# Residual of seven slabs added feature by token, with rows from DRAM, and 28 more filler products

### What is the reference?

```python
h = relu(layernorm(x))                       # x: 4096 x 128
a = adj + eye(4096)
d = rsqrt(sum(a, axis=1))
x = x + (d[:, None] * a * d[None, :]) @ (h @ weight) + bias
h = relu(layernorm(x))
sens = exp(-(1 / adj - 1) ** 2 / 0.5)
x = x + where(adj < 1, sens, 0) @ (h @ W + B)
```

### What was edited?

For the seven slabs other than this core's own, the residual is formed feature by token. The tokens come turned (the same array that the prologue reads). Two rows over all tokens, the token mean and the root of the degree, are made per partition, transposed on VectorE in blocks of 32, stored to a DRAM tensor, and loaded back as rows broadcast to all partitions. VectorE computes (x - mean + centred bias) * root and adds it into the PSUM bank, ahead of the slab's last two groups of products. The identity's share is no longer part of the residual: GpSimd adds the identity matrix to the diagonal tiles of the cells (s, s). TensorE makes the token means with 32 one-column products at the end of each slab of the prologue. A residual buffer takes three cells instead of one, and one load of tokens and rows stands 8 loads before the end of the cells' queue. There are 8 unit products in front of the prologue and 20 in front of row 3's degree. The own slab keeps its old form.

```diff
@@ -59,6 +59,8 @@
...
 XT0 = BASE - N // CELL
+XB_END = XB0 + XB * XB_CELLS
+EARLY_ROOTS, EARLY_AT, ROOTS_LATE_AT = 5, 12, 5
 def last_group(slot):
...
@@ -76,8 +78,12 @@
...
 CONSTS_AT = 9
+ROWS_AT = 2
+XB_BEFORE = [8]
+TURN = 32
 ROW0_FROM = 1
-FILLERS = {5: 12}
+FILLERS = {3: 20, 5: 12}
+FIRST_FILLERS = 8
 PROJECT_LAG, LAYER1_LAG, RESIDUAL_LEAD = 2, 3, 1
...
@@ -429,6 +443,17 @@
...
             return col_sum[:, (first - 2) * W:(end - 2) * W]
+        def products_through(j, end):
+
+            places = [n for n, item in enumerate(x for x in work[:end] if x[0] == "cells") if item[2][0] // 2 == j]
+            return places[-1] + 1
+
+        stepped_work = len(work) - OTHER * (PAIRS - STEPS)
+
+        def rows_read(n):
+
+            return P // TURN * 16 * (2 if ORDER[n] < EARLY_ROOTS else 3)
+
         own_steps = sorted(set(OWN_PRODUCT))
...
@@ -441,17 +466,42 @@
...
             return own[:, q * EDGE_T:(q + 1) * EDGE_T, :]
+        def rows_of(j):
+
+            return token_rows_d[:, j * SLAB:(j + 1) * SLAB].rearrange("(o r) i -> o r i", o=1).to_broadcast([P, 2, SLAB])
+
+        def store_rows(eng, row, turned, first, end):
+
+            tiles = slice(first * SLAB_T, end * SLAB_T)
+            for a in range(P // TURN):
+                eng.dma_start(token_rows_d[row].rearrange("(t a i) -> a t i", t=TILES, a=P // TURN)[a, tiles],
+                              turned[a * TURN + tiles.start:a * TURN + tiles.stop, :]).then_inc(rows_out, 16)
+
         @block.sync
         def _(sp):
+            def load_tokens(n):
+
+                j = ORDER[n]
+                sp.wait_ge(residual_ready, n - XB + 1)
+                if j == OTHER:
+                    sp.dma_start(xb[n % XB], x_d).then_inc(xb_in[n % XB], 32)
+                    return
+                sp.dma_start(xb[n % XB], xt_d[j]).then_inc(xb_in[n % XB], 16)
+                sp.wait_ge(rows_out, rows_read(n))
+                sp.dma_start(xb_rows[n % XB], rows_of(j)).then_inc(xb_in[n % XB], 16)
+
             for j in range(SLABS):
                 sp.dma_start(xt[j], xt_d[j]).then_inc(xt_in[j], 16)
             for turn, load in enumerate(loads):
+                if len(loads) - turn in XB_BEFORE:
+                    load_tokens(XB + XB_BEFORE.index(len(loads) - turn))
                 if load.over >= 0:
                     sp.wait_ge(summed, sums_through(load.over))
                 if load.after:
                     sp.wait_ge(multiplied, load.after)
                 if load.over_tokens:
                     sp.wait_ge(centred, SLABS)
+                    sp.wait_ge(means_summed, 1)
                 if load.over_sums >= 0:
...
@@ -483,13 +535,26 @@
...
         def _(pe):
+            def keep_clock(count):
+
+                for _ in range(count):
+                    pe.matmul(bank[DEG_BANK][:, P:2 * P], ident[:, :], ident[:, :], start=True, stop=True)
+
             pe.wait_ge(made, 8)
+            keep_clock(FIRST_FILLERS)
             def centre0(j):
                 pe.wait_ge(xt_in[j], 16)
                 if j >= 2:
                     pe.wait_ge(squared0, j - 1)
                 pe.matmul(bank[j % 2][:, :], centre[:, :], xt[j], start=True, stop=True).then_inc(centred, 1)
+
+            def mean0(j):
+                for t in range(SLAB_T):
+                    k = j * SLAB_T + t
+                    last = pe.matmul(bank[DEG_BANK][:, TILES + k:TILES + k + 1], xt[j][:, tile_cols(t)], share[:, :],
+                                     start=True, stop=True)
+                return last
             def project0(j):
...
@@ -512,6 +577,11 @@
...
                 project0(j)
+                last = mean0(j)
+            last.then_inc(means_summed, 1)
+            pe.wait_ge(bias_in, 16)
+            pe.matmul(bank[DEG_BANK][:, 2 * TILES:2 * TILES + 1], centre[:, :], bias_turned, start=True, stop=True)\
+              .then_inc(means_summed, 1)
             opened = set()
...
@@ -596,18 +664,18 @@
...
                 if j < OTHER:
+                    pe.wait_ge(residual_ready, n + 1)
                     for g in range(STEPS, PAIRS):
                         cell_products(g, (2 * j, 2 * j + 1))
-                else:
-                    pe.wait_ge(own_out, own_groups)
-                    pe.wait_ge(dlog_ready, STEPS + 1)
-                    pe.matmul(bank[j][:, :], ident[:, :], own_acc[:, :], start=True, stop=False, skip_group_check=True)
+                    return
+                pe.wait_ge(own_out, own_groups)
+                pe.wait_ge(dlog_ready, STEPS + 1)
+                pe.matmul(bank[j][:, :], ident[:, :], own_acc[:, :], start=True, stop=False, skip_group_check=True)
                 pe.wait_ge(residual_ready, n + 1)
                 for t in range(SLAB_T):
-                    rest = xb[n % XB][:, t, :] if j < OTHER else residual_own[:, t, 1:D + 1]
-                    last = pe.matmul(bank[j][:, tile_cols(t)], rest, ident[:, :], start=False, stop=True,
+                    last = pe.matmul(bank[j][:, tile_cols(t)], residual_own[:, t, 1:D + 1], ident[:, :], start=False, stop=True,
                                      skip_group_check=True)
-                last.then_inc(slab_done, 1)
+                last.then_inc(own_done, 1)
             def turn_own():
...
@@ -751,14 +820,15 @@
...
             def copy_own(n):
-                act.wait_ge(slab_done, n + 1)
+                act.wait_ge(own_done, 1)
                 act.activation(mixed_own, bank[OTHER][:, :], ACT.Copy).then_inc(mixed_out, 1)
             def norm_parts(n):
                 j = ORDER[n]
-                act.wait_ge(slab_done, n + 1)
                 if j == OTHER:
                     act.wait_ge(centred1, 1)
+                else:
+                    act.wait_ge(multiplied, products_through(j, len(work)))
                 if n >= 2:
...
@@ -774,13 +844,22 @@
...
                 if s == CONSTS_AT:
+                    act.wait_ge(means_summed, 2)
                     act.dma_start(weight[1][:, :], w_d[1]).then_inc(consts_in, 16)
                     for n in range(2):
                         act.dma_start(bias[n][:, :], b_d[n].rearrange("(o f) -> o f", o=1).to_broadcast([P, D])).then_inc(consts_in, 16)
+                if s == ROWS_AT:
+                    act.wait_ge(means_ready, 1)
+                    store_rows(act, 0, means_turned, 0, SLABS)
+                if s == EARLY_AT:
+                    act.wait_ge(roots_ready, 2)
+                    store_rows(act, 1, roots_turned, 0, EARLY_ROOTS)
                 if s == STEPS - 1:
-                    wait_slots(act, range(XB0, XB0 + XB))
-                    for j in range(XB):
-                        act.dma_start(xb[j], x_d[ORDER[j]].rearrange("p (t f) -> p t f", f=D)).then_inc(xb_in[j], 16)
+                    wait_slots(act, range(XB0, XB_END))
+                    act.wait_ge(rows_out, rows_read(0))
+                    for n in range(XB):
+                        act.dma_start(xb[n], xt_d[ORDER[n]]).then_inc(xb_in[n], 16)
+                        act.dma_start(xb_rows[n], rows_of(ORDER[n])).then_inc(xb_in[n], 16)
                 if s == EDGES_FROM + 1:
...
@@ -825,6 +904,13 @@
...
                     .then_inc(made, 1)
+
+            for s in range(STEPS):
+                slot = slot_of[s, s]
+                pool.wait_ge(summed, number[load_of[s, s]] + 1)
+                for a in range(STEP_T):
+                    square_at = store[:, slot, a, a * P:(a + 1) * P]
+                    pool.tensor_tensor(square_at, square_at, ident[:, :], ALU.add).then_inc(eyed, 1)
         @block.vector
...
@@ -952,33 +1038,47 @@
...
                 refine(newton1, 4 * n, vseed[:, tiles], var[:, tiles], vtmp[:, tiles], rstd1[:, tiles])
-            def add_bias(n):
-
-                if n == 0:
-                    dve.wait_ge(consts_in, 3 * 16)
-                dve.wait_ge(xb_in[n % XB], 16 * (n // XB + 1))
-                tokens = xb[n % XB]
+            turned = [0]
+
+            def residual(n):
+
+                j, tokens, rows_in = ORDER[n], xb[n % XB], xb_rows[n % XB]
+                dve.wait_ge(xb_in[n % XB], 2 * 16 * (n // XB + 1))
+                if j == OTHER:
+                    own_residual(tokens.rearrange("p (t f) -> p t f", f=D))
+                    return
+                turned[0] += 1
+                dve.tensor_tensor(tokens, tokens, rows_in[:, 0], ALU.subtract).then_inc(less_mean, 1)
+                dve.wait_ge(less_mean, turned[0])
+                dve.scalar_tensor_tensor(tokens, tokens, centred_bias, rows_in[:, 1], ALU.add, ALU.mult).then_inc(residual_turned, 1)
+                dve.wait_ge(residual_turned, turned[0])
+                dve.wait_ge(multiplied, products_through(j, stepped_work))
+                dve.tensor_tensor(bank[j][:, :], bank[j][:, :], tokens, ALU.add).then_inc(residual_ready, 1)
+
+            def own_residual(tokens):
+
+                dve.wait_ge(consts_in, 3 * 16)
```

(91 more changed lines are left out.)

### What does the profiler show before the change?

The page is one execution under the profiler, slowest core; times in us unless marked ns, Lnnn a source line. Parts: engine busy times, 40 slices in busy tenths (PEclk is TensorE's granted clock), DMA queues, the critical chain, the costliest instruction groups (busy, mean ns, idle before and its releaser), DMA issues.

```text
span 354.4 us, 4728 instructions; the slowest of 8 cores (348.2 to 354.4 us)
## 1 busy us (share of the span) xinstructions
PE 321.2 (91%) x1156; PEld 195.0 (55%) x1156; DVE 247.7 (70%) x419; ACT 147.9 (42%) x352; POOL 2.8 (1%) x20
## 2 busy tenths in 40 slices
PE   5995686893989799999998999999899999999997
PEld 2874433361435565455563756564564566756664
DVE  0269866967687689746868698768963879984541
ACT  3232230030303032030307854566599498789600
POOL 3000000000000000000000000000000000000000
PEclk9999589698899989999999999999999999999999
DMA  6999999999999987796959678499992021100000
GB/s 176 313 330 342 331 334 334 323 337 339 326 335 338 328 307 243 257 311 231 285 200 362 111 283 268 149 279 314 345 334 109 30 62 31 31 1 2 0 0 30
DMA packets 19385, 80.25 MB, mean 226 GB/s; under 512 B 2080, under 2 KB 2848, under 8 KB 13344
## 3 DMA queue, kind: packets, MB, share of 16 engines
q1 hardware_dynamic: 18352, 78.91, 67.8%
q10 hardware_dynamic: 1008, 1.05, 1.2%
HBM read 79.69 MB, written 0.26 MB: 226 GB/s over the span
## 4 chain that ended last, share of the span: by engine, by line
PE 43%; DMA 30%; SPq 14%; DVE 9%; issue 3%; DVEq 0%
DMA store<-adj_cells 30%; PE bank L555 18%; SPq L469 13%; PE bank L641 7%; PE bank L560 6%; DVE row_part L870 5%; PE bank L574 3%; PE bank L631 2%; PE bank L608 2%; PE bank L622 2%; DVE own_sum L948 1%; PE bank L652 1%; SPq L447 1%; PE bank L537 1%; DVE row_part L891 1%
## 5 line engine op out<-in xcount | busy, mean ns | idle before, releaser
L555 PE MATMUL bank<-store,support 128*128 128x512 f32 x308 | 147.5, 623 | 4.5 <-DMA store<-adj_cells 4.5
L555 PEld LDWEIGHTS bank<-store,support 128*128 128x128 f32 x308 | 60.7, 201 | 69.6 <-issue 68.5
L870 DVE TENSOR_TENSOR row_part<-row_part,store 128x1024 f32<-128x1024 f32 x46 | 56.4, 1225 | 29.1 <-DMA store<-adj_cells 25.8
L560 PE MATMUL bank<-store,support 128*128 128x256 f32 x280 | 67.4, 390 | 4.3 <-ACT support L725 4.3
L560 PEld LDWEIGHTS bank<-store,support 128*128 128x128 f32 x280 | 54.1, 195 | 20.9 <-issue 14.6
L702 ACT ACTIVATE degree<-bank 128x2 f32<-128x2 f32 (+1 forms) x15 | 2.6, 171 | 145.8 <-PE bank L537 145.8
L574 PE MATMUL bank<-store,support 128*128 128x512 f32 x64 | 28.5, 593 | 1.4 <-DMA store<-adj_own 1.4
L641 PE MATMUL bank<-store 128*128 128x512 f32 x56 | 25.0, 592 | 0.0
L932 DVE TENSOR_TENSOR store<-store 128x1024 f32<-128x1024 f32 x16 | 19.4, 1222 | 7.7 <-ACT store L741 7.7
L916 DVE TENSOR_TENSOR store<-store 128x1024 f32<-128x1024 f32 (+3 forms) x26 | 21.6, 830 | 3.8 <-DMA store<-adj_cells 3.8
L919 DVE TENSOR_TENSOR store<-store 128x1024 f32<-128x1024 f32 (+3 forms) x26 | 21.7, 836 | 2.7
(11 more groups left out here) (100 smaller groups left out, 298.3 us busy)
## 6 DMA issues: line engine op xcount, KB each, us to landing
store<-adj_cells SPq DMA_DIRECT2D x39, 1024.0 KB, 24.1
store<-adj_cells SPq DMA_DIRECT2D x22, 512.0 KB, 10.0
store<-adj_own SPq DMA_DIRECT2D x8, 1024.0 KB, 6.8
store<-adj_cells SPq DMA_DIRECT2D x31, 256.0 KB, 10.6
store<-adj_cells SPq DMA_DIRECT2D x8, 768.0 KB, 18.1
store<-x_turned SPq DMA_DIRECT2D x8, 256.0 KB, 6.8
store<-x_tiles SPq DMA_DIRECT2D x5, 256.0 KB, 2.7
store<-x_tiles ACTq DMA_DIRECT2D x3, 256.0 KB, 8.3
```

The costliest lines, as they stand in the source:

```text
L555: last = pe.matmul(bank[j][:, :].rearrange("p (h w) -> p h w", w=W), support[:, k, 0:D], cut, start=first, stop=False, skip_group_check=True)
L560: last = pe.matmul(bank[j][:, half], support[:, k, 0:D], store[:, slot, a, :], start=first and n == 0, stop=False, skip_group_check=True)
L870: add = dve.tensor_tensor(pair, pair, c[:, at:at + 2], ALU.add)
```

### What were the times without the change?

| what | value |
| --- | --- |
| time, median of 3 runs | 353.65 us (353.25 to 357.11) |
| profiled execution | 355.92 us |
| span of its slowest core (core 1) | 354.4 us (cores: 348.2 to 354.4) |
| mean granted TensorE clock, core 1 | 0.957 |
| TensorE matmul busy | 321.2 us, 91% |
| VectorE / ScalarE / GpSimd busy | 247.7 / 147.9 / 2.8 us |
| DMA | 80.25 MB, 226 GB/s |

### What happened to the run time?

Change in run time: +1.8%.

The change made the kernel slower: 361.29 us (360.68 to 361.83) against 354.8 us (353.25 to 357.11, here with the profiled execution counted, 353.65 without it), ratio 1.0177, 95% interval 1.0109 to 1.0245. Timed again on another chip the ratio was 1.0215 (1.0169 to 1.0260). The forecast was 347.5 us.

A forecast was written before the change was run, and what follows sets the result against it. The prediction took TensorE, fully busy, to bound the tail where the residual is added: 353.65 - 7.3 (turning matmuls removed) + 1.2 (later data) = 347.5 us, range 342.5 to 354.

The forecast's parts named there:

- later data: In the transfers near the tail: later arrival of data was allowed 1 to 2 us, entered in the sum as +1.2.
- six more held cells: Near 250 us: nine cells held instead of three, listed among the smaller costs and in the 358 us slower outcome.
- 0.5 MB more a slab: On the DMA: row broadcasts add 0.5 MB per slab, 1.5 MB of it near 250 us, where share is 0.97.
- strongest way to a slower end: Last products starved by held cells and eight queued loads, slot release delayed by late prologue: 358 us; slower overall 0.09.
- the late prologue: In the prologue: its lateness delays slot release, one part of the slower outcome of 358 us.
- The term for the gain: In the residual tail: seven of eight slabs' turning matmuls leave TensorE, worth 7.3 us, with no TensorE work replacing them.
- The turning products: TensorE's turning matmuls in the residual tail: 8.4 us for eight slabs (x64, two passes each), seven worth 7.3 us.
- runs one slab ahead: In the tail: VectorE gates each slab's last products but stays a slab ahead; a slab takes TensorE some 10 us.
- the longer prologue is absorbed: Token means add about 7.6 us; first adjacency product moves from 38.5 to some 46 us, without reaching the end.

### Why was the prediction wrong?

The prediction said 347.5 us, from 7.3 us of TensorE work taken off a tail in which TensorE was always busy, less 1.2 us for later data. The kernel took 361.29 us, ratio 1.0177. The tail here is what follows the start of the last degree.

**The main cause** is that the new residual buffers hold nine cells of the store instead of three from step 13 on. With this alone put into the kernel before, and nothing else of the change, it took 355.84 instead of 351.07 us, ratio 1.0133 (1.0099 to 1.0166). The placement then puts a late cell into the slots of one of the last own pieces (the loads of this core's own columns); the sync queue waits 20.1 us for its product, where before the piece went out from 228 us, and the cells behind it go out from 249.8 to 279.9 us instead of 233.2 to 259.1 us. On the slowest core of the changed kernel TensorE then waits 4.8 us for cells in the tail, and the clock falls to its lower level behind the wait: eight passes of 256 columns take 3.75 us instead of 1.89. In the kernel before with nine cells held TensorE waits for no cells in the tail; there it stands 2.0 us for VectorE's sum over the late own pieces, the same eight passes behind it take 3.76 us, and that core's tail is 95.6 us instead of 92.1.

Which wait carries the loss is not isolated. With nine cells held and the slots of the own pieces free early, the 20 us wait was gone, another of 24.7 us stood in the same queue, and the ratio was 1.0261 (1.0207 to 1.0314). Without any row loads and with nine cells held, the 20 us wait stayed and all tails were 89.8 to 90.6 us; the ratio of 1.0076 came from ahead of the last degree, which the slowest core reached at 260.61 us, against 257.81 us with three cells held on another chip. What is shown is that holding nine cells costs 1.3%, not one path by which it does.

**The second cause** is the row loads, 1%: with the change's ratio at 1.0215, the same loads from an input tensor gave 1.0111 (one place for all partitions) and 1.0112 (128 places) on the same chip, and without any row loads it was 1.0076 on another. It is not the bytes (the loads from the input have as many, and what they cost above no row loads lies inside the intervals), and not that all partitions read one place. The mechanism stays open beyond "the tensor that the kernel writes itself".

**The step that failed** is the term for later data, "I allow 1 to 2 us". The two causes were worth 4.8 us (355.84 less 351.07) and 4.0 us (362.17 less 358.17 on one chip). The prediction had both on its list, as six more held cells and as 0.5 MB more a slab, and named the right event as its strongest way to a slower end, "six more held cells and eight loads queued behind the first residual starve the last products", but gave a slower kernel a chance of 0.09 in all. Of that event the held cells came true; the late prologue, its other half, cost nothing, and the queue stood only 1.5 us at the first residual on the slowest core. The trace of before showed what the room was: the DMA share was 0.97 in 240:250 us and still 0.83 in 260:270 us on core 1, where the tail begins at 262.25 us.

```profile
260.00:270.00 10.00, 10.00 (x34) 5.64 (x33) 4.12 (x9) 9.72 (x29) 0.00 (x0) 1.00 0.83 301
```

That the piece would come late could have been worked out from the placement function, which names product 94 for it instead of 86.

**The term for the gain was too large as well.** The turning products were priced as 8.4 us for eight slabs. On the chain of waits of before each slab has only 0.89 us of them, so seven are 6.2 us. The first of the eight, on core 1 (start, length):

```profile
278.75 0.89 PE bank L608 x8
```

TensorE's busy time in the tail fell by 5.4 us (89.49 to 84.09 us on core 0) and its idle time grew by 3.3 us (2.62 to 5.87 us), so that the best cores gained 2.2 us of tail (92.11 to 89.96 us). Of the new idle time 2.5 us are waits for the residual, which VectorE now has to add before the slab's last products:

```profile
PE bank L628 <- DVE bank L1056: 2.5, 2, 1.7
...
DVE store L1018 <- ACT store L810: 10.1, 6, 3.2
```

These are waits of core 0 after. VectorE itself waits 10.1 us for ScalarE's part of the edge weights (L810), which stands in its queue between the residuals. That wait is not new (11.2 us on the same core before); new is that TensorE's last products of a slab stand behind the residual. The chain of waits shows it too: before, the tail was almost wholly TensorE's; after, on core 0 it runs through ScalarE and VectorE:

```profile
280.10 1.06 ACT store L805
282.01 1.14 ACT store L808
283.24 1.06 ACT store L810
285.53 1.22 DVE store L1012
```

The forecast that the residual would not hold up TensorE, as it "runs one slab ahead, and a slab takes TensorE some 10 us", was true on average and not for the first slabs, where the edge weights crowd both engines.

**What held:** the longer prologue is absorbed. The first adjacency product came 4.2 us later (42.69 instead of 38.45 us), where some 7.6 us were forecast. The mean products and the fillers alone, in the kernel before, gave ratio 1.0003 (0.9973 to 1.0034), and the slowest core reached the last degree at 262.59 us against 262.25. And the moved work is a gain once its costs are gone: without rows and with three cells held the ratio was 0.990 (0.9831 to 0.9969), with all eight tails at 89.7 to 90.7 us instead of 92.1. Gain and costs add up: -1.0% (work moved), +1.3% to +1.8% (held cells: 1.0133 alone, and 1.0076 over 0.990 between the two kernels without rows), +1.0% (rows) come to +1.3% to +1.8%, where 1.8% to 2.2% was measured. By the quotient of the medians the moved work gave 0.5% (349.36 against 351.2 us), which makes the held cells 1.3% between the two kernels without rows, and the sum +1.8%. These runs stood on several chips and each ratio has an interval of 0.3% to 0.7% either way, so the sum is no closer than that.

**Why it hurts only four cores.** While both cores of a pair stream, they load alike: 336 GB/s on core 0 and 336 GB/s on core 1 in 80:100 us of the changed kernel. In its tail they do not; core 0 and core 1 in 260:275 us:

```profile
260.00:275.00 15.00, 14.28 (x38) 6.95 (x37) 8.66 (x15) 12.88 (x26) 0.00 (x0) 1.00 1.04 362
```

```profile
260.00:275.00 15.00, 13.96 (x39) 7.44 (x39) 6.91 (x11) 14.63 (x34) 0.00 (x0) 0.89 0.85 206
```

Core 0 is 6.3 us ahead at the last degree (254.84 against 261.18 us) and gets its loads at 362 GB/s; core 1 has 206, waits for cells, and ends 14.5 us behind; its TensorE is granted 0.77 of the clock in 275:290 us, after it has idled. All four pairs show it: 346 to 367 GB/s on the earlier core, 206 to 221 on the later. The Trainium skill, "HBM Reference", section "Specifications (TRN2)", says that the two cores of a domain share its bandwidth, and a core that streams alone gets more than its half. The trace agrees in so far as core 0 rises above its 336 GB/s while core 1 falls, but sharing alone does not account for the 206: the pair moved 672 GB/s in 80:100 us and only 568 in 260:275 us. With the same loads read from 128 places of an input, on another chip, the cores of a pair were as far apart (253.99 and 259.31 us at the last degree) and moved 326 and 322 GB/s there. On one chip the later cores moved 167 to 183 GB/s with the change and 293 to 303 with those loads. So the low rate of the later core goes with the reads of `token_rows`; why they slow one core of a pair and not the other no run tells, and none had one core of a pair idle.

### What carries over to other kernels?

Where transfers wait for free slots of a store, a new buffer is not priced by its bytes but by the loads that it delays: run the placement with the new reservation and look which product each late load now waits for. That names candidates and no price, for with the late cell moved away another wait of the same queue took its place. A cut of a fully busy engine's work is worth what its links on the chain of waits are worth, and only until the next engine's waits appear; here TensorE's idle time in the tail grew by 3.3 us. A short wait can cost more than its length, when the clock falls behind it: 2.0 us of waiting went with 3.4 us of longer tail. Look at all cores of both traces, since one core of a pair may gain (2.2 us of tail here) where the other loses (5.6 us), and the slowest counts.

### What did the runs show of the hardware?

- Seven loads of 512 KB of rows from a DRAM tensor that the kernel wrote itself cost about 1% more (1.0215, 1.0169 to 1.0260) than as many from an input (1.0111 from one place, 1.0054 to 1.0168; 1.0112 from 128 places), all on one chip. The later core of each pair moved 167 to 183 GB/s in 260:275 us with the first, 263 to 282 and 293 to 303 with the others.
- Reading the same two stretches of 2 KB for all 128 partitions was no slower than reading 128 different places: 358.17 and 358.77 us, intervals of 0.6% either way.
- In the profiled executions spans within a pair differed by up to 4.6 us before, by up to 9.6 us with nine cells held in the kernel before, and by up to 14.5 us in the change.
- After 1.99 us of idling TensorE was granted 0.50 of its clock in 260:265 us on one core; after 1.62 us, at the same point of the same program, another core was granted 1.00.
- GpSimd's 28 adds of 128 x 128 took 728 ns each, 19.8 us in all. VectorE's row additions of 1024 elements took 1237 ns on average in that kernel and 1225 ns without those adds (core 0).
